# A convolution block on one core: f and its scaled copy rounded in two instructions, their lower halves made in two

## The chip, the cores and the metric

The kernel runs on one core of a Trainium2 chip. The metric is the device time of one execution in microseconds (us), median of several runs.

## What is computed

Input x has 32 images of 512 channels, 56 by 56. Cut to what matters:

```python
f = relu(einsum('nchw,oc->nohw', gn(x), W_conv) + b_conv)       # 512 -> 128 channels
g = relu(gn(x).mean((2, 3)) @ W_conv.T + b_conv)                # one number per image and channel
kern1 = ((g * wk + bk) * wck + bck)      # 5x5 taps for each image and channel
kern2 = ((g * wk2 + bk2) * wck2 + bck2)  # 3x3 taps, dilation 2
o1, o2 = depthwise(f, kern1), depthwise(f, kern2)
y = concat([einsum(o1, W_fuse) + b_fuse, einsum(o2, W_fuse) + b_fuse])   # 2 x 256 channels
return x + y
```

gn is a group norm over 32 groups of 16 channels.

## The kernel before

An image is worked through in seven groups of eight rows (`GROUPS`, index j; g = 7n + j counts them over all images). Each group is one step. Since the taps are linear in `g` of the formula above (a number for each image and channel, `gain` in the kernel; below g is a group's number), the depthwise convolution of f is one with fixed taps on f plus one on gain x f. So the kernel keeps a pair, f and gf = gain x f, cut into seven 8x8 tiles: `f_pair` is [128, 7 tiles, 2, 64] in fp32, of the two the first is f. The pair is split into a rounded fp16 part and the fp16 remainder, `fp[:, 0, :]` and `fp[:, 1, :]` (896 elements each), a DMA on SyncE's queue transposes both in one transfer from `fp` into one of three slots of `ft`, and TensorE multiplies `ft` by band matrices (the taps) into `even_bank` and `odd_bank`.

One step of TensorE (`step` in the tensor block): wait until the transpose of group g has landed (`t_done`), `bands` into `even_bank` and `odd_bank`, the 1x1 convolution `conv_in` of group g + 2 into `f_bank`, `fuse` of group g into `y_banks` (it waits for `ol_ready`, the remainder of the band sums), then the last `bands` of the step. Every product is made three times (high by high, high by low, low by high).

What ScalarE does in a step, in the order written: two of four roundings of x (`round_x`, L521) for group g + 3, `round_band` of `even_bank` and of `odd_bank` (L545), two more roundings of x, then for the group g + 2 `make_f` (L530, from `f_bank`), `make_gf` (L535), once an image the rounding of the new weights (L508), and `round_f` (L542). `round_f(g)` waits until gf is there (`gf_ready`) and the transpose of the group before has left `fp` (`t_done` at 16 g).

GpSimd makes in each step the remainders `x_lo` of four channel blocks (`split_x`, L386) and then that of the pair (`rest_of_f`, L393), which waits for `fh_ready` and for `t_done`; once an image the remainder of the new weights stands ahead of it (L412). VectorE makes the remainders `o_lo` of the band sums (L763), adds y to x (L773), and takes the statistics of later images (L657). The pair's remainder of the very first group is VectorE's too (L754). SyncE's queue issues in each step the transpose of group g + 2 (after `fl_ready`), a store and a load of 896 KB.

`fp` is a single buffer: rounding, remainder and transpose of a group must be over before the next group's rounding starts. At the start, before the loop, the groups 0 and 1 go through make_f, make_gf and round_f, and TensorE runs matmuls without use (`keep_busy`) until the first transpose has landed.

Of the kernel before, what the change touches and what calls it, by code (L numbers as in the profile page):

```python
# [5 lines left out]
ALU = mybir.AluOpType  # L6
ACT = mybir.ActivationFunctionType
# [23 lines left out]
TILES = W // TILE_COLS  # L31
# [41 lines left out]
def build(nc, x, w_conv, b_conv, wk, bk, wck, bck, wk2, bk2, wck2, bck2, w_fuse, b_fuse, out):  # L73
# [3 lines left out]
    with ExitStack() as ctx:  # L77
# [14 lines left out]
        f_pair = sb("f_pair", [P, TILES, 2, TILE])  # L92

        fp = sb("fp", [P, 2, TILES * 2 * TILE], F16)
# [73 lines left out]
            return b[:, 0:2 * BAND].rearrange("p (k n) -> p k n", k=2)  # L168

        y_halves = y_banks[:, :].rearrange("p (h k n) -> p h k n", h=2, k=2)  # L170
        f_all = f_pair[:, :, :, :].rearrange("p q a m -> p (q a m)")

        first_loaded = [sem(f"first_loaded{k}") for k in range(GROUPS)]

# [47 lines left out]
        f_ready = sem("f_ready")  # L222
        gf_ready = sem("gf_ready")
        fh_ready = sem("fh_ready")
        fl_ready = sem("fl_ready")
# [130 lines left out]
        def _(pool):  # L356
# [30 lines left out]
                                       x_hi[:, s, t, 0:CHUNK].bitcast(F32), ALU.subtract).then_inc(xl_ready, 1)  # L387

            def rest_of_f(g):
                pool.wait_ge(fh_ready, g + 1)  # L390
                if not isinstance(g, int) or g > 0:
                    pool.wait_ge(t_done, 16 * g)
                pool.tensor_tensor(fp[:, 1, :], f_all, fp[:, 0, :], ALU.subtract).then_inc(fl_ready, 1)  # L393

            def split_shift(n):

# [48 lines left out]
            for at, a0, b0, T, k in ((0, 0, T1, T1, s), (T1, 2 * T1, 2 * T1 + T2, T2, s + 2)):  # L445
                pool.tensor_scalar(tap_coef[:, 1, at:at + T], taps[:, a0:a0 + T], taps[:, k:k + 1], None, ALU.mult)
                ins = pool.tensor_scalar(tap_coef[:, 0, at:at + T], taps[:, b0:b0 + T], taps[:, k:k + 1],
                                         taps[:, k + 1:k + 2], ALU.mult, ALU.add)
# [5 lines left out]
            for k, width in enumerate((K1, K2)):  # L454
                for row in range(width):
                    at = k * T1 + row * width
                    ins = pool.tensor_copy(tap_rows[k][:, width - 1 - row, :], tap_half[:, at:at + width])
# [38 lines left out]
        def _(act):  # L496
# [27 lines left out]
            def make_f(g):  # L524
                act.wait_ge(f_done, g + 1)
                if not isinstance(g, int) or g > 0:
                    act.wait_ge(fl_ready, g)
                by_rows = f_bank[:, 0:CHUNK].rearrange("p (r q c) -> p q r c", q=TILES, c=TILE_COLS)
                by_tiles = f_pair[:, :, 0, :].rearrange("p q (r c) -> p q r c", c=TILE_COLS)
                nc.scalar.activation(by_tiles, by_rows, ACT.Relu,  # L530
                                     bias=bias_f[:, 0:1], scale=f_scale[:, 0:1]).then_inc(f_ready, 1)

            def make_gf(g):
                act.wait_ge(f_ready, g + 1)
                nc.scalar.activation(f_pair[:, :, 1, :], f_pair[:, :, 0, :], ACT.Copy,  # L535
                                     scale=gain[:, 0:1]).then_inc(gf_ready, 1)

            def round_f(g):
                act.wait_ge(gf_ready, g + 1)
                if not isinstance(g, int) or g > 0:  # L540
                    act.wait_ge(t_done, 16 * g)
                nc.scalar.activation(fp[:, 0, :], f_all, ACT.Copy).then_inc(fh_ready, 1)  # L542

            def round_band(b, to):
                nc.scalar.activation(o_hi[:, :, to, :], band_columns(b), ACT.Copy,  # L545
# [2 lines left out]
            def step(n, j, here, there, final=False):  # L548
                g = group_no(n, j)
                lead, rounds = g + CONV_LEAD, not (final and j + ROUND_LEAD >= GROUPS)  # L550
                convs = not (final and j + CONV_LEAD >= GROUPS)
                at = ahead(j, ROUND_LEAD, here, there)
                if rounds:

                    if j + ROUND_LEAD >= GROUPS:
                        act.wait_ge(x_loaded[j + ROUND_LEAD - GROUPS], loads_of(n + 1))
                    round_x(j + ROUND_LEAD, at, (0, 1))
                act.wait_ge(even_done, g + 1)
                round_band(even_bank, EVEN)
                if j == NORM_FROM and not final:  # L560
                    square_deviations(n + 1)
                act.wait_ge(odd_done, g + 1)
                round_band(odd_bank, ODD)
                if rounds:
                    round_x(j + ROUND_LEAD, at, (2,))
                    if j == NORM_FROM and not final:
                        root(n + 1)
                    round_x(j + ROUND_LEAD, at, (3,))
                if convs:
                    if j + CONV_LEAD == GROUPS:  # L570
                        image_biases(lead, n + 1)
                    make_f(lead)
                    make_gf(lead)
                    if j == NORM_FROM and not final:
                        round_weights(n + 1)
                    round_f(lead)

            def image(n, final):
                here, there = act.snap(slot(n)), act.snap(slot(n + 1))
# [39 lines left out]
            act.wait_ge(scales_ready, 1)  # L619
            image_biases(0, 0)  # L620
            make_f(0)
            make_gf(0)
            round_f(0)
            act.wait_ge(first_loaded[2], 16)
            round_x(2, 2 * CHUNK, range(CT))
            make_f(1)
            make_gf(1)
            round_f(1)
            with act.Fori(0, N - 1) as n:
                image(n, False)  # L630
            image(N - 1, True)
# [7 lines left out]
        def _(dve):  # L639
# [64 lines left out]
            for j in range(1, GROUPS):  # L704
                dve.wait_ge(first_loaded[j], 16)
                ins = channel_stats(j * CHUNK, j)
# [43 lines left out]
            dve.wait_ge(x_loaded[0], loads_of(1))  # L750
            channel_stats(HW, 0, (0, 1))

            dve.wait_ge(fh_ready, 1)
            nc.vector.tensor_tensor(fp[:, 1, :], f_all, fp[:, 0, :], ALU.subtract).then_inc(fl_ready, 1)  # L754
            dve.wait_ge(bands2_ready, 1)

            link(nc.vector.tensor_scalar(band_hi[:, :, :], band_f32[:, :, :], tap_scale[:, 0:1], None, ALU.mult))
# [247 lines left out]
```

## Time and profile before

| what | us |
|---|---|
| median of 3 runs | 1738.57 |
| lowest and highest | 1736.51, 1738.71 |
| the profiled execution | 1736.14 |
| its span, first to last instruction | 1734.4 |
| busy in it: TensorE, GpSimd, VectorE, ScalarE | 1700.6, 1422.7, 1368.0, 1268.2 |

Busy time is the union of an engine's instructions. PE is TensorE's matmuls, PEld its weight loads, DVE VectorE, ACT ScalarE, POOL GpSimd, SP SyncE; a q behind the name is the engine's queue. An arrow and a name in brackets behind a row tell how long the engine was idle before it and what ended that. L542 is line 542 of the kernel before; the kernel after has a few lines more, so its numbers are shifted.

### The profile page before, as it was taken

The page shows a single profiled execution, that of the slowest core. Times are in us where ns is not written, and L with a number is a line of the kernel's source. Part 1 is how long each engine was busy: PE and PEld are TensorE (multiplying, and loading weights), DVE is VectorE, ACT ScalarE, POOL GpSimd, SP SyncE. Part 2 cuts the span into 40 slices and gives each one's busy share as a digit, 9 for nine tenths or more (in the row PEclk, how much of TensorE's full clock was granted, in tenths as well). Part 3 has the DMA queues.
Part 4 walks back from the last instruction along what each step waited for, and adds up shares of the span by engine and source line. Part 5 has one row for each costly group of instructions (what it writes and reads, how often), then busy time and mean ns, then how long its engine had stood idle before and what let it go on. Part 6 is the DMA issues. An engine that isn't in the chain of part 4 may idle for free.

```text
span 1734.4 us, 56745 instructions
## 1 busy us (share of the span) xinstructions
PE 1700.6 (98%) x19679; PEld 1572.1 (91%) x19679; DVE 1368.0 (79%) x2376; ACT 1268.2 (73%) x2188; POOL 1422.7 (82%) x1342
## 2 busy tenths in 40 slices
PE   5999999999999999999999999999999999999997
PEld 4889999999999999999999999999999999999997
DVE  7778888778878788888788888788887787887864
ACT  3667777777777777777777777777777777777774
POOL 7778888888888888888888888888888888888883
PEclk9999999999999999999999999999999999999999
DMA  8799999999999999999999999999999999999976
GB/s 296 181 287 304 305 301 307 314 304 304 304 302 308 315 301 307 302 307 314 302 306 302 305 301 315 305 305 302 304 305 314 305 302 306 302 308 314 299 203 201
DMA packets 646547, 514.49 MB, mean 297 GB/s; under 512 B 416768, under 2 KB 646400, under 8 KB 646528
## 3 DMA queue, kind: packets, MB, share of 16 engines
q1 hardware_dynamic: 645664, 513.86, 100.5%
q10 hardware_dynamic: 864, 0.40, 0.1%
q8 instruction: 10, 0.16, 0.0%
q14 instruction: 9, 0.07, 0.0%
HBM read 205.92 MB, written 205.52 MB: 237 GB/s over the span
## 4 chain that ended last, share of the span: by engine, by line
PE 92%; DMA 3%; POOL 1%; ACT 1%; SPq 1%; DVE 1%; issue 0%; DVEq 0%; POOLq 0%; ACTq 0%
PE f_bank L843 11%; PE f_bank L845 10%; PE f_bank L844 10%; PE y_banks L843 10%; PE y_banks L844 10%; PE y_banks L845 10%; PE even_bank L905 7%; PE even_bank L907 7%; PE even_bank L906 7%; PE odd_bank L906 3%; PE odd_bank L907 3%; PE odd_bank L905 3%; DMA ft<-fp 2%; DMA x_ring<-in_x_dram 2%; POOL fp L393 1%; PE y_banks L952 1%
## 5 line engine op out<-in xcount | busy, mean ns | idle before, releaser
L386 POOL TENSOR_TENSOR x_lo<-x_ring,x_hi 128x448 fp32r<-128x448 f32 x896 | 930.0, 1070 | 4.5 <-ACT x_hi L521 4.4
L657 DVE BATCH_NORM_STATS2 stats<-x_ring 128x6 f32 (+1 forms) x896 | 510.3, 615 | 224.7 <-DMA x_ring<-in_x_dram 223.9
L393 POOL TENSOR_TENSOR fp<-f_pair,fp 128x896 f16<-128x896 f32 x223 | 423.5, 1899 | 253.3 <-ACT fp L542 253.3
L773 DVE SCALAR_TENSOR_TENSOR x_ring<-y_banks,bfuse,x_ring 128x896 f32 (+3 forms) x512 | 513.1, 1018 | 41.2 <-PE y_banks L845 40.8
L521 ACT ACTIVATE x_hi<-x_ring 128x448 fp32r (+1 forms) x896 | 465.8, 566 | 0.0
L905 PE MATMUL even_bank<-band_hi,ft 128*128 128x96 f16 (+3 forms) x3136 | 385.9, 202 | 2.9 <-DMA ft<-fp 1.7
L907 PE MATMUL even_bank<-band_hi,ft 128*128 128x96 f16 (+3 forms) x3136 | 386.5, 201 | 0.0
L906 PE MATMUL even_bank<-band_lo,ft 128*128 128x96 f16 (+3 forms) x3136 | 386.2, 202 | 0.0
L843 PE MATMUL f_bank<-x_hi,wn_hi 128*128 128x448 f32 (+1 forms) x896 | 348.2, 389 | 2.6 <-ACT f_pair L530 1.4
L905 PEld LDWEIGHTS even_bank<-band_hi,ft 128*128 128x128 f16 x3136 | 296.7, 98 | 50.5 <-issue 46.1
L845 PE MATMUL f_bank<-x_hi,wn_lo 128*128 128x448 f32 (+1 forms) x896 | 328.6, 367 | 0.0
L844 PE MATMUL f_bank<-x_lo,wn_hi 128*128 128x448 f32 (+1 forms) x896 | 328.3, 366 | 0.0
L843 PE MATMUL y_banks<-o_hi,wfuse_hi 128*128 128x448 f32 x896 | 327.3, 365 | 0.4 <-DVE o_lo L763 0.3
L844 PE MATMUL y_banks<-o_lo,wfuse_hi 128*128 128x448 f32 x896 | 326.4, 364 | 0.0
L845 PE MATMUL y_banks<-o_hi,wfuse_lo 128*128 128x448 f32 x896 | 325.8, 364 | 0.0
L907 PEld LDWEIGHTS even_bank<-band_hi,ft 128*128 128x128 f16 x3136 | 300.2, 98 | 0.6
L906 PEld LDWEIGHTS even_bank<-band_lo,ft 128*128 128x128 f16 x3136 | 300.1, 98 | 0.0
L542 ACT ACTIVATE fp<-f_pair 128x896 f16<-128x896 f32 x224 | 212.5, 949 | 104.3 <-DMA ft<-fp 102.2
L530 ACT ACTIVATE f_pair<-f_bank,bias_f,f_scale 128x448 f32<-128x448 f32 x224 | 162.4, 725 | 153.1 <-PE f_bank L845 151.8
L907 PE MATMUL odd_bank<-band_hi,ft 128*128 128x96 f16 (+1 forms) x1568 | 211.8, 204 | 0.0
L906 PE MATMUL odd_bank<-band_lo,ft 128*128 128x96 f16 (+1 forms) x1568 | 210.1, 204 | 0.0
L905 PE MATMUL odd_bank<-band_hi,ft 128*128 128x96 f16 (+1 forms) x1568 | 208.4, 204 | 0.0
(122 smaller groups left out, 2548.0 us busy)
## 6 DMA issues: line engine op xcount, KB each, us to landing
x_ring<-in_x_dram SPq DMA_DIRECT2D x224, 896.0 KB, 6.3
out_dram<-x_ring SPq DMA_DIRECT2D x223, 896.0 KB, 4.9
ft<-fp SPq DMA_TRANSPOSE x224, 4.1
out_dram<-x_ring SPq DMA_DIRECT2D x2, 336.0 KB, 4.6
wconv_raw<-in_L_conv_W_conv_dram ACTq DMA_DIRECT2D x1, 256.0 KB
out_dram<-x_ring SPq DMA_DIRECT2D x1, 224.0 KB, 4.5
wfuse_raw<-in_L_conv_W_fuse_dram ACTq DMA_DIRECT2D x1, 128.0 KB
taps_row<-in_L_conv_wck_dram ACTq DMA_DIRECT2D x2, 0.0 KB
```

Source lines behind the costliest of these rows:

```text
L386: pool.tensor_tensor(x_lo[:, s, t, 0:CHUNK], x_ring[:, t, bass.ds(at, CHUNK)], x_hi[:, s, t, 0:CHUNK].bitcast(F32), ALU.subtract).then_inc ...
L393: pool.tensor_tensor(fp[:, 1, :], f_all, fp[:, 0, :], ALU.subtract).then_inc(fl_ready, 1)
L521: nc.scalar.activation(x_hi[:, small_slot(j), t, 0:CHUNK], x_ring[:, t, bass.ds(at, CHUNK)], ACT.Copy).then_inc(xh_ready, 1)
L542: nc.scalar.activation(fp[:, 0, :], f_all, ACT.Copy).then_inc(fh_ready, 1)
L657: ins = nc.vector.bn_stats(stats[:, t, bass.ds(BN * k, BN)], x_ring[:, t, bass.ds(at, CHUNK)])
L773: ins = nc.vector.scalar_tensor_tensor(xs, y_halves[:, h, :, lo:hi], bfuse[:, h:h + 1], xs, ALU.add, ALU.add)
L843: nc.tensor.matmul(dst, w[0], m[0], start=start, stop=False)
L844: nc.tensor.matmul(dst, w[0], m[1], start=False, stop=False)
L845: return nc.tensor.matmul(dst, w[1], m[0], start=False, stop=stop)
L905: nc.tensor.matmul(dst, fh, bh, start=fresh and q == 0, stop=False, skip_group_check=True)
L906: nc.tensor.matmul(dst, fh, bl, start=False, stop=False, skip_group_check=True)
L907: ins = nc.tensor.matmul(dst, fl, bh, start=False, stop=q == order[-1], skip_group_check=True)
```

## The change

The rounding of the pair is split by a (0 is f, 1 is gf): `round_f` rounds f's seven tiles as soon as f and the buffer are there, and the new `round_gf` rounds those of gf; each raises `fh_ready` by one, so that it counts to two in a group. GpSimd's `rest_of_f` becomes two instructions, each of which waits for its rounding; the second one signals SyncE. The same is done on VectorE for the first group. In the loop both roundings stand where the one stood, behind `make_gf`; before the loop `round_f` stands ahead of `make_gf`.

```diff
-        f_all = f_pair[:, :, :, :].rearrange("p q a m -> p (q a m)")
+        fp_parts = fp[:, :, :].rearrange("p b (q a m) -> p b q a m", q=TILES, a=2)
...
             def rest_of_f(g):
-                pool.wait_ge(fh_ready, g + 1)
                 if not isinstance(g, int) or g > 0:
                     pool.wait_ge(t_done, 16 * g)
-                pool.tensor_tensor(fp[:, 1, :], f_all, fp[:, 0, :], ALU.subtract).then_inc(fl_ready, 1)
+                for a in range(2):
+                    pool.wait_ge(fh_ready, 2 * g + a + 1)
+                    ins = pool.tensor_tensor(fp_parts[:, 1, :, a, :], f_pair[:, :, a, :], fp_parts[:, 0, :, a, :],
+                                             ALU.subtract)
+                ins.then_inc(fl_ready, 1)
...
             def round_f(g):
-                act.wait_ge(gf_ready, g + 1)
+                act.wait_ge(f_ready, g + 1)
                 if not isinstance(g, int) or g > 0:
                     act.wait_ge(t_done, 16 * g)
-                nc.scalar.activation(fp[:, 0, :], f_all, ACT.Copy).then_inc(fh_ready, 1)
+                nc.scalar.activation(fp_parts[:, 0, :, 0, :], f_pair[:, :, 0, :], ACT.Copy).then_inc(fh_ready, 1)
+
+            def round_gf(g):
+
+                act.wait_ge(gf_ready, g + 1)
+                nc.scalar.activation(fp_parts[:, 0, :, 1, :], f_pair[:, :, 1, :], ACT.Copy).then_inc(fh_ready, 1)
...
                     round_f(lead)
+                    round_gf(lead)
...
             make_f(1)
+            round_f(1)
             make_gf(1)
-            round_f(1)
+            round_gf(1)
```

ScalarE ahead of the loop, from the first group's f to the loop's first rounding of x; before:

```order
28 L530 ACTIVATE f_pair<-f_bank,bias_f,f_scale 128x7x64
29 L535 ACTIVATE f_pair<-f_pair,gain 128x7x64
30 L542 ACTIVATE fp<-f_pair 128x896
31 L521 ACTIVATE x_hi<-x_ring 128x448 x4
32 L530 ACTIVATE f_pair<-f_bank,bias_f,f_scale 128x7x64
33 L535 ACTIVATE f_pair<-f_pair,gain 128x7x64
34 L542 ACTIVATE fp<-f_pair 128x896
35 L629 UNCONDITIONAL_BRANCH
36 L629 ISA
37 L521 ACTIVATE x_hi<-x_ring 128x448
```

and now:

```order
28 L533 ACTIVATE f_pair<-f_bank,bias_f,f_scale 128x7x64
29 L545 ACTIVATE fp<-f_pair 128x7x64
30 L538 ACTIVATE f_pair<-f_pair,gain 128x7x64
31 L550 ACTIVATE fp<-f_pair 128x7x64
32 L524 ACTIVATE x_hi<-x_ring 128x448 x4
33 L533 ACTIVATE f_pair<-f_bank,bias_f,f_scale 128x7x64
34 L545 ACTIVATE fp<-f_pair 128x7x64
35 L538 ACTIVATE f_pair<-f_pair,gain 128x7x64
36 L550 ACTIVATE fp<-f_pair 128x7x64
37 L640 UNCONDITIONAL_BRANCH
```

The rounding of f (L545) has moved ahead of the scaled copy (L538) for both groups, and that of gf (L550) stands behind it.

ScalarE in a step of the loop, with its waits; before:

```order
53 L530 ACTIVATE f_pair<-f_bank,bias_f,f_scale 128x7x64 [waits fl_ready]
54 L535 ACTIVATE f_pair<-f_pair,gain 128x7x64 [waits f_ready]
55 L541 REGISTER_ALU [waits gf_ready]
56 L542 ACTIVATE fp<-f_pair 128x896 [waits t_done]
57 L521 ISA
58 L521 ACTIVATE x_hi<-x_ring 128x448
```

and now:

```order
55 L533 ACTIVATE f_pair<-f_bank,bias_f,f_scale 128x7x64 [waits fl_ready]
56 L538 ACTIVATE f_pair<-f_pair,gain 128x7x64 [waits f_ready]
57 L544 REGISTER_ALU [waits f_ready]
58 L545 ACTIVATE fp<-f_pair 128x7x64 [waits t_done]
59 L550 ACTIVATE fp<-f_pair 128x7x64 [waits gf_ready]
60 L524 ISA
61 L524 ACTIVATE x_hi<-x_ring 128x448
```

Both roundings stand behind the scaled copy; the first carries the wait for the transpose.

GpSimd in the same step, behind the last remainder of x; before:

```order
82 L386 TENSOR_TENSOR x_lo<-x_ring,x_hi 128x448
83 L392 ISA [waits fh_ready]
84 L393 TENSOR_TENSOR fp<-f_pair,fp 128x896 [waits t_done]
85 L385 ISA
86 L386 ISA [waits xh_ready]
87 L386 TENSOR_TENSOR x_lo<-x_ring,x_hi 128x448
```

and now:

```order
83 L386 TENSOR_TENSOR x_lo<-x_ring,x_hi 128x448
84 L391 ISA
85 L393 ISA [waits t_done]
86 L394 TENSOR_TENSOR fp<-f_pair,fp 128x7x64 [waits fh_ready]
87 L393 REGISTER_ALU
88 L394 TENSOR_TENSOR fp<-f_pair,fp 128x7x64 [waits fh_ready]
89 L385 ISA
```

One remainder of 896 elements has become two of 448, each with its own wait for `fh_ready`.

## Rows read from the trace of the kernel before

**Rows 1.** The page, busy time, share of the span and instructions of each engine.

```profile
PE 1700.6 (98%) x19679; PEld 1572.1 (91%) x19679; DVE 1368.0 (79%) x2376; ACT 1268.2 (73%) x2188; POOL 1422.7 (82%) x1342
```

**Rows 2.** Stretches: length, busy PE, PEld, DVE, ACT, POOL, clock, DMA share, GB/s.

```profile
60.00:97.00 37.00, 33.99 (x372) 30.72 (x370) 26.65 (x49) 24.28 (x45) 27.95 (x27) 1.00 0.86 230
135.00:1710.00 1575.00, 1575.00 (x18387) 1459.57 (x18386) 1255.09 (x2156) 1184.00 (x2036) 1316.80 (x1196) 1.00 1.02 301
```

**Rows 3.** Timeline: start, us, engine, line, what, [idle before]; ScalarE, GpSimd, SyncE's queue, VectorE.

```profile
768.10 0.93 ACT L542 ACTIVATE fp<-f_pair 128x896 f16<-128x896 f32 x1
...
804.85 0.95 ACT L542 ACTIVATE fp<-f_pair 128x896 f16<-128x896 f32 x1 [0.46 <-DMA ft<-fp]
805.71 1.03 ACT L521 ACTIVATE x_hi<-x_ring 128x448 fp32r x2
...
812.09 0.95 ACT L542 ACTIVATE fp<-f_pair 128x896 f16<-128x896 f32 x1 [0.15 <-DMA ft<-fp]
...
820.57 0.94 ACT L542 ACTIVATE fp<-f_pair 128x896 f16<-128x896 f32 x1
...
805.97 1.89 POOL L393 TENSOR_TENSOR fp<-f_pair,fp 128x896 f16<-128x896 f32 x1 [1.32 <-ACT fp L542]
...
808.02 1.52 SPq L294 DMA_TRANSPOSE ft<-fp  x1
...
801.11 0.68 DVE L763 SCALAR_TENSOR_TENSOR o_lo<-odd_bank,o_scale,o_hi 128x448 fp32r<-128x448 f32 x1 [0.17 <-ACT o_hi L545]
```

**Rows 4.** The same timeline, TensorE: a fuse, and the first bands of two steps.

```profile
802.76 0.37 PE L843 MATMUL y_banks<-o_hi,wfuse_hi 128*128 128x448 f32 x1
...
806.10 0.20 PE L905 MATMUL even_bank<-band_hi,ft 128*128 128x80 f16 x1
...
813.59 0.20 PE L905 MATMUL even_bank<-band_hi,ft 128*128 128x80 f16 x1
```

**Rows 5.** Waits from 135 to 1710 us: total, times, longest.

```profile
POOL fp L393 <- ACT fp L542: 231.4, 180, 1.5
...
ACT fp L542 <- DMA ft<-fp: 84.2, 163, 0.9
```

**Rows 6.** Groups of instructions of the whole span, shapes apart: busy, mean ns, idle before.

```profile
L386 POOL TENSOR_TENSOR x_lo<-x_ring,x_hi 128x448 fp32r<-128x448 f32 x896 | 930.0, 1070 | 4.5 <-ACT x_hi L521 4.4
...
L521 ACT ACTIVATE x_hi<-x_ring 128x448 fp32r x868 | 451.6, 565 | 0.0
...
L535 ACT ACTIVATE f_pair<-f_pair,gain 128x448 f32<-128x448 f32 x224 | 150.5, 672 | 7.3
```

**Rows 7.** Timeline of the start: ScalarE, VectorE, GpSimd.

```profile
40.49 0.67 ACT L535 ACTIVATE f_pair<-f_pair,gain 128x448 f32<-128x448 f32 x1
43.56 0.95 ACT L542 ACTIVATE fp<-f_pair 128x896 f16<-128x896 f32 x1 [2.40 <-DMA ft<-fp]
...
38.00 1.09 DVE L754 TENSOR_TENSOR fp<-f_pair,fp 128x896 f16<-128x896 f32 x1 [0.20 <-ACT fp L542]
...
46.77 0.68 DVE L763 SCALAR_TENSOR_TENSOR o_lo<-odd_bank,o_scale,o_hi 128x448 fp32r<-128x448 f32 x1
...
37.35 0.26 POOL L486 TENSOR_TENSOR band_f<-band_f,band_term 128x36 f32<-128x36 f32 x1
...
38.17 1.04 POOL L486 TENSOR_TENSOR band_f<-band_f,band_term 128x36 f32<-128x36 f32 x1
```

**Rows 8.** The same timeline, TensorE: its first fuse, and three waits.

```profile
47.58 0.47 PE L843 MATMUL y_banks<-o_hi,wfuse_hi 128*128 128x448 f32 x1
...
66.56 0.21 PE L905 MATMUL even_bank<-band_hi,ft 128*128 128x80 f16 x1 [0.37 <-DMA ft<-fp]
...
85.42 0.44 PE L843 MATMUL f_bank<-x_hi,wn_hi 128*128 128x450 f32 x1 [1.14 <-POOL wn_lo L412]
...
92.97 0.21 PE L905 MATMUL even_bank<-band_hi,ft 128*128 128x80 f16 x1 [1.14 <-DMA ft<-fp]
```

More of the change, by code:

```diff
@@ L621, in _ @@
             make_f(0)
+            round_f(0)
             make_gf(0)
-            round_f(0)
+            round_gf(0)
             act.wait_ge(first_loaded[2], 16)
@@ L751, in _ @@
             channel_stats(HW, 0, (0, 1))
-            dve.wait_ge(fh_ready, 1)
-            nc.vector.tensor_tensor(fp[:, 1, :], f_all, fp[:, 0, :], ALU.subtract).then_inc(fl_ready, 1)
+            for a in range(2):
+                dve.wait_ge(fh_ready, a + 1)
+                ins = nc.vector.tensor_tensor(fp_parts[:, 1, :, a, :], f_pair[:, :, a, :], fp_parts[:, 0, :, a, :],
+                                              ALU.subtract)
+            ins.then_inc(fl_ready, 1)
             dve.wait_ge(bands2_ready, 1)
```

## Prediction

> **What bounds the kernel now.** I read the busy shares first, then TensorE's busy time by stretches of the span, then who waits for whom in the loop, and last the order in time of one image and of the start.
>
> TensorE is busy 98% of the span and no other engine over 82% [rows 1]. By stretches it is plainer: from 135 to 1710 us TensorE is busy 1575.00 of 1575.00 us, at granted clock 1.00, while VectorE, ScalarE and GpSimd have 320, 391 and 258 us to spare [rows 2]. Between 60 and 97 us it lacks 37.00 - 33.99 = 3.01 us. The change touches no matmul, so in the loop it can save nothing; it can only lose, if f's transposed halves come too late. Outside the loop at most those 3 us can come back.
>
> The path that could become the bound is a ring through the single buffer `fp`. Landing of one transpose, rounding on ScalarE (L542), remainder on GpSimd (L393), issue and landing of the next transpose. Around 805 us: rounding starts at 804.85 when the transpose before it has landed, GpSimd starts at 805.97, SyncE issues at 808.02, and the next landing releases L542 at 812.09 [rows 3]. That is 3.17 us from rounding to issue, 4.07 us in flight, 7.24 us in all, against a mean TensorE step of about 7.5 us (52.5 us for an image's seven steps: L542 after the weights' rounding stands at 768.10 and again at 820.57). The ring is faster by only 0.25 us, and once an image it starts afresh late, behind the weights (768.10: no wait for a transpose before it).
>
> How much room each landing has is in the same rows: the landings at 804.85 and 812.09 are used by TensorE's `even_bank` matmuls from 806.10 and 813.59, so 1.25 and 1.50 us later [rows 3, 4]. They are the fifth and the sixth landing after the fresh start at 768.10, so a ring longer by d would have eaten 5d and 6d. Both give the same limit: **d = 0.25 us per step**. In all the loop the longest wait of L542 for a landing was 0.9 us [rows 5].
>
> **The change in the loop.** ScalarE: one rounding of 896 elements a partition, 0.95 us, becomes two of 448. The nearest row is the same engine's Copy of 448 elements, 565 ns on its own [rows 6], and two in a row take 1.03 us [rows 3], so the second begins 0.46 us after the first. The new form reads and writes runs of 64 elements; the scaled copy L535 has these runs on both sides and takes 672 ns [rows 6], but with a scale from memory. So 0.57 to 0.67 for a half, I take 0.57, being the nearer operation: 1.03 us for both, ScalarE's queue 0.1 us a step longer (0.3 at the upper end). Behind them stand x_hi and o_hi; ScalarE is busy 75% in the loop [rows 2]. `o_lo`, made from o_hi, ends at 801.79 in one step, and the fuse matmuls that read it start at 802.76 [rows 3, 4]: 0.97 us of room hides 0.1 to 0.3.
>
> GpSimd: 896 elements take 1.89 us [rows 3], 448 elements of x_lo 1.07 us [rows 6]. A line through both gives 0.25 us fixed and 1.83 ns an element, thus two halves 2.14 us, bounds 1.89 (split free) and 2.5 (runs of 64 dearer by a sixth). But the first half may start when the first rounding is done, and GpSimd is idle then: it waited 231 us in 180 steps for L542 [rows 5]. So after a landing: 0.57 rounding, 0.17 to GpSimd's start (805.97 less 804.85 + 0.95), 2.14 for the halves, 0.15 to the issue, 3.03 us against 3.17. **d = -0.14 us**, the ring becomes shorter; with the low ends -0.38, with the high ends 0.67 + 0.17 + 2.5 + 0.15 = 3.49, so +0.32. In the one step an image where GpSimd comes late from the new weights' remainder, both roundings are long done and the split costs its full 0.25 us once; four shorter turns follow, and at the fifth landing the sum is 0.25 - 4 x 0.14 = -0.3 us. SyncE still gets one signal, from the second half, so its queue and the x loads and stores in it are moved only by these tenths. The added waits of ScalarE and GpSimd hit signals that are there already. Price of the loop: **0**.
>
> **The start.** Here the order changes too: round_f now stands ahead of make_gf. For g = 0 nothing is waited for but f: make_f, half, scaled copy, half instead of make_f, copy, whole; ScalarE is 0.1 us later at the end, VectorE's remainder (1.09 us whole [rows 7]) gets its first half earlier, so the first transpose goes out 0.1 us earlier, bounds 0.3 earlier and 0.3 later. For g = 1 round_f waits for the first transpose (L542 waited 2.40 us until 43.56), and make_gf, which was done before that wait (40.49 to 41.16 [rows 7]), is now queued behind it. After the landing ScalarE runs 0.46 + 0.70 + 0.46 = 1.6 us where it ran 0.86 (950 ns less the overlap), 0.7 us more, and x_hi and both o_hi of step 0 come behind it. The remainder o_lo ended at 47.45 and TensorE's first fuse matmul began at 47.58 [rows 7, 8], so there is no room: TensorE is **0.7 us later** at 48 us. The transpose of g = 1 itself goes out as before, since GpSimd has its first half while gf is made.
>
> Then it is paid back. TensorE waited 0.37 us for a landing until 66.56, 1.14 us for the weights' remainder until 85.42 and 1.14 us for a landing until 92.97 [rows 8]. At 66 us the ring has gained 2 to 3 times 0.14, TensorE comes at its own pace, 0.7 - 0.37 = 0.3 us later than before. The weights' chain starts from a load that stands behind the transposes in SyncE's queue, so it comes 0 to 0.5 us earlier, and the landing before 92.97 likewise, less GpSimd's 0.25 us. That wipes out the 0.7 us and leaves about 0.3 us: **start -0.3 us**, bounds -3.0 (all of TensorE's idle time there gone) and +0.7 (nothing paid back), +1.0 with the late first transpose.
>
> A remark on VectorE and GpSimd at the start. The 36-element GpSimd add that takes 0.26 us took 1.04 us at 38.17, just as VectorE's L754 ran from 38.00 for 1.09 us [rows 7]. The Trainium skill ("SBUF — State Buffer", section "SBUF: two separate sides") says that an instruction of VectorE with two SBUF inputs and one of GpSimd exclude each other for the whole instruction, whichever starts first; by that rule, with which this row agrees, each of VectorE's two halves may wait for a GpSimd instruction of 0.3 to 0.4 us, the first transpose goes out 0.2 us later instead of 0.1 earlier, and the sum for the start would be 0.0 instead of -0.3.
>
> **Sum.** The profiled execution took 1736.14 us, its span 1734.4 and 1.7 around it. 1736.14 + 0 - 0.3 = 1735.8. It lies 2.4 us under the median of the runs, 1738.57, and near their lowest, 1736.51; by the median the sum would be 1738.3. I take a value between, 1737.5.
>
> **Rivals.** First, slower: the ring outgrows TensorE. For: room of only 0.25 us a step, and a new GpSimd form whose price no row shows for runs of 64. Against: additions of 36 elements in short runs take 0.26 us [rows 7], less than the line's fixed part and slope give (0.32), so short runs look free. It decides when a half of L393 takes over 1.24 us (0.57 + 0.17 + 2.48 + 0.15 + 0.05 between them = 3.42). At 1.40 us a half, d is 0.57, six steps lose 3.4 us an image less the 1.5 us of room, 1.9 us in 31 images: +60 us, about 1797. Chance 0.04; a loss of 4 to 20 us from a d just past the limit is in it.
>
> Second, faster: the shorter ring and the earlier load remove nearly all idle time of TensorE from 60 to 97 us, 3.0 us, and the 0.7 us of the start doesn't show: 1738.57 - 3.0 = 1735.6, and with 0.6 us of luck in the runs it counts as faster by 0.2%. For: each of these waits ends in the ring or in a load behind it. Against: the weights' wait hangs on statistics of a load that is still in flight, which the change doesn't touch. Chance 0.03.
>
> Third, the change doesn't do what it says: GpSimd's halves are "each behind its rounding", but nothing of it becomes early. For: in the loop round_f still stands behind make_gf, so only the rounding itself is split, and SyncE gets its signal from the second half alone. Against: GpSimd sits idle when the first rounding ends [rows 5]. Were its first half to start only after both roundings, the ring would be 1.03 + 0.17 + 2.14 + 0.15 = 3.49 us from rounding to issue, d = 0.32, and an image lost 6 x 0.32 - 1.5 = 0.4 us: +13 us, 1751. Chance 0.01.
>
> **How the numbers follow.** A measurement of this kernel can tell about 0.2%, 3.5 us, from no change (the three runs span 2.2 us). My forecast with its small shifts has 0.92, the first rival 0.04, the second 0.03, the third 0.01. So faster 0.03, within 0.2% 0.92, slower 0.05. The range holds the scatter of the runs from 1736.1 (the profiled one) to 1738.7, widened by 1.9 us below for the second rival's side and by 2.3 us above for the start's +1.0 and for a d just past the limit: 1734.2 to 1741.0.
>
> **What would show it.** TensorE busy for the whole of 135 to 1710 us again; halves of about 0.57 us on ScalarE and 1.05 on GpSimd; from rounding to issue about 3.0 us; the mean wait of ScalarE for a landing smaller; TensorE's first fuse matmul near 48.3 us, and waits near 85 and 93 us shorter. Wrong it is if GpSimd's half takes over 1.24 us, or `even_bank` matmuls wait for transposes in the loop.

## The result, and the profile after

The changed kernel takes 1754.3 us (median of 6 runs, 1753.31 to 1760.57) against 1737.1 us for the kernel before, measured along with it. The ratio is 1.0108, 95% interval 1.0089 to 1.0126 (the quotient of the two medians is 1.0099). The profiled execution is the longest of the six, 1760.57 us, its span 1758.8.

The pieces that the change touches, in the page's groups of the changed kernel (line, engine, operation, shapes, count, busy us, mean ns, idle before and its releaser; L394 answers to L393 of [rows 3], L545 to L542, and L386 and L524 to [rows 6]):

```profile
L386 POOL TENSOR_TENSOR x_lo<-x_ring,x_hi 128x448 fp32r<-128x448 f32 x896 | 929.6, 1068 | 14.9 <-ACT x_hi L524 14.4
...
L394 POOL TENSOR_TENSOR fp<-f_pair,fp 128x448 f16<-128x448 f32 x446 | 455.6, 1043 | 210.1 <-ACT fp L545 210.1
...
L524 ACT ACTIVATE x_hi<-x_ring 128x448 fp32r (+1 forms) x896 | 465.9, 566 | 0.0
...
L545 ACT ACTIVATE fp<-f_pair 128x448 f16<-128x448 f32 x224 | 128.3, 573 | 118.7 <-DMA ft<-fp 118.0
```

A half costs 0.57 us on ScalarE and 1.04 on GpSimd. The timeline of the changed kernel around 803 us, answering to [rows 3]:

```profile
802.99 0.58 ACT L545 ACTIVATE fp<-f_pair 128x448 f16<-128x448 f32 x1 [0.49 <-DMA ft<-fp]
803.48 0.56 ACT L550 ACTIVATE fp<-f_pair 128x448 f16<-128x448 f32 x1
...
803.65 2.04 POOL L394 TENSOR_TENSOR fp<-f_pair,fp 128x448 f16<-128x448 f32 x2 [0.79 <-ACT fp L545]
...
805.93 1.52 SPq L294 DMA_TRANSPOSE ft<-fp  x1
```

From rounding to issue it is 805.93 - 802.99 = 2.94 us where it was 3.17. This part of the ring became shorter, as forecast, and the kernel slower. Where TensorE lost its time, by stretches and by its waits in the loop (answering to [rows 2] and [rows 5]):

```profile
60.00:97.00 37.00, 35.48 (x380) 32.10 (x377) 27.80 (x51) 25.92 (x51) 29.84 (x33) 1.00 0.88 234
...
135.00:1710.00 1575.00, 1561.81 (x18108) 1435.95 (x18107) 1248.64 (x2137) 1168.16 (x2214) 1328.22 (x1385) 1.00 1.01 298
```

```profile
DVE stats L668 <- DMA x_ring<-in_x_dram: 216.4, 145, 3.5
...
ACT fp L545 <- DMA ft<-fp: 104.5, 134, 2.8
...
PEld small_bank L880 <- ACT dev L506: 18.4, 29, 1.9
...
PE small_bank L880 <- ACT dev L506: 9.6, 10, 1.5
...
PE even_bank L919 <- DMA ft<-fp: 3.2, 5, 1.0
```

The start gained: 35.48 us busy of 37 in place of 33.99. In the loop TensorE now stands idle for 13.2 us. Most of it (9.6 us) is neither a transpose nor anything that the prediction looked at. It is the wait of L880, the second small matmul of the norm, which averages the squared deviations and stands in the middle of `conv_in` in step 4 of every image (`between` in `conv_in`). Its input comes from a chain of small instructions: VectorE copies the group means (`grp`) and subtracts (`dev`, L689; L678 before), ScalarE squares (L506), TensorE multiplies. Before the change L866, the same matmul, never waited from 135 us on. Put side by side matmul by matmul, the changed kernel is 1.6 us ahead at 93 us and 24.4 behind at the end; of the 26 us between, 15 were lost ahead of and between the norm's small matmuls, 5 at `even_bank`. About 3.4 us more are clock: after the waits of 1.0 and 1.5 us near 553 and 558 us the granted clock is 0.51, the 1.2 GHz level, for 3.4 us, and once more at 938 us; each of the two stretches costs half its length. The last 3 us are spread over other matmuls. (The 26 us are more than the 13.2 us of idle time, because a matmul that follows the one before it later than at TensorE's usual pace, or runs at the lower clock, still counts as busy.)

```profile
559.70:563.10 3.40, 3.40 (x10) 3.07 (x11) 2.82 (x11) 2.09 (x6) 2.48 (x4) 0.51 1.10 315
```

One bad image, in the changed kernel's timeline, SyncE's queue, VectorE, GpSimd, ScalarE and TensorE:

```profile
540.37 2.47 SPq L294 DMA_TRANSPOSE ft<-fp  x1
543.39 0.39 SPq L302 DMA_DIRECT2D out_dram<-x_ring  x1
544.26 0.39 SPq L312 DMA_DIRECT2D x_ring<-in_x_dram  x1
548.54 3.27 SPq L294 DMA_TRANSPOSE ft<-fp  x1
552.36 0.39 SPq L302 DMA_DIRECT2D out_dram<-x_ring  x1
553.28 0.39 SPq L312 DMA_DIRECT2D x_ring<-in_x_dram  x1
...
552.94 2.21 DVE L668 BATCH_NORM_STATS2 stats<-x_ring 128x6 f32 x4 [3.33 <-DMA x_ring<-in_x_dram]
...
556.06 2.14 DVE L787 SCALAR_TENSOR_TENSOR x_ring<-y_banks,bfuse,x_ring 128x896 f32 x2
558.12 0.15 DVE L687 COPY grp<-small_bank 128x8 f32<-128x8 f32 x1
558.30 0.83 DVE L689 TENSOR_TENSOR dev<-chan,grp 128x4 f32<-128x4 f32 x1
...
557.01 2.10 POOL L386 TENSOR_TENSOR x_lo<-x_ring,x_hi 128x448 fp32r<-128x448 f32 x2
...
559.16 0.20 ACT L506 ACTIVATE dev<-dev 128x4 f32<-128x4 f32 x1 [2.31 <-DVE dev L689]
...
559.42 0.40 PE L880 MATMUL small_bank<-dev,group_avg 128*128 128x4 f32 x2 [1.51 <-ACT dev L506]
```

The same place before, around 815 us:

```profile
810.59 2.21 DVE L657 BATCH_NORM_STATS2 stats<-x_ring 128x6 f32 x4 [1.23 <-DMA x_ring<-in_x_dram]
...
815.76 0.15 DVE L676 COPY grp<-small_bank 128x8 f32<-128x8 f32 x1
815.95 0.28 DVE L678 TENSOR_TENSOR dev<-chan,grp 128x4 f32<-128x4 f32 x1
...
815.07 2.08 POOL L386 TENSOR_TENSOR x_lo<-x_ring,x_hi 128x448 fp32r<-128x448 f32 x2
...
816.26 0.21 ACT L503 ACTIVATE dev<-dev 128x4 f32<-128x4 f32 x1 [0.98 <-DVE dev L678]
...
816.83 0.28 PE L866 MATMUL small_bank<-dev,group_avg 128*128 128x4 f32 x2
```

Two things differ. **First, SyncE.** It needed 1.5 us to issue a transpose before, and now 2.5 to 3.3 us here; store and load stand behind it, the load's statistics come late (3.33 us of waiting), and with them everything that VectorE has to do before `dev`. What the long issues have in common is a load far from landing: in the changed kernel, from 135 us on, 34 transposes were issued with 2.8 us or more left until the load before them had landed, and 33 of them took SyncE over 1.7 us; of the 52 issued with under 2.2 us left, or with no load in flight, 2 did, both in the last 50 us of the kernel. **Second, dev.** A subtraction of four elements takes 0.83 us in place of 0.28. It ends at 559.13, and GpSimd's pair of x_lo ends at 559.11. Also in images in which nothing is late it is long now:

```profile
501.21 2.08 POOL L386 TENSOR_TENSOR x_lo<-x_ring,x_hi 128x448 fp32r<-128x448 f32 x2
...
502.62 0.69 DVE L689 TENSOR_TENSOR dev<-chan,grp 128x4 f32<-128x4 f32 x1
```

It ends at 503.31, GpSimd's pair at 503.29. Before, the pair had begun 0.88 us ahead of dev, so dev waited for the end of the pair's first instruction, 0.28 us; now GpSimd is earlier, the pair has begun 1.41 us ahead, and dev has to wait for the end of the second. How much room that chain had can be read too. Where TensorE waits, L880 starts 0.26 us after ScalarE's square (559.42 - 559.16). Before, the square began at 816.26, so L866 could have run at 816.52, and ran at 816.83: 0.3 us of room, of which dev's growth by 0.4 takes all, in every image. In an image in which nothing else is late, TensorE then loses only about 0.1 us.

So the theory for the experiments was: the loss comes from the shorter ring, not from the split instructions, by (a) transposes issued so close behind the load that SyncE's queue is held up, and (b) GpSimd's new place in time against VectorE, which makes `dev` long. The rivals: the extra instructions cost by themselves; the new order of the start; the length of the ring alone, a change of which makes transposes late for `even_bank`, as in the prediction.

### The profile page after: what moved, and what is told of

It reads as the page before. It is cut to its first block, busy times and chain, and to the rows that moved or that the text cites. A ratio compares the mean times of both kernels' runs of the same rounds, so it can differ in the third digit from the quotient of the medians.

```text
span 1758.8 us, 57627 instructions
## 1 busy us (share of the span) xinstructions
PE 1711.5 (97%) x19679; PEld 1571.0 (89%) x19679; DVE 1376.3 (78%) x2377; ACT 1272.0 (72%) x2412; POOL 1456.6 (83%) x1565
## 4 chain that ended last, share of the span: by engine, by line
PE 54%; DMA 21%; ACT 6%; DVE 5%; POOL 5%; issue 5%; SPq 3%; ACTq 0%; POOLq 0%; DVEq 0%
DMA ft<-fp 14%; DMA x_ring<-in_x_dram 6%; PE f_bank L857 6%; PE y_banks L857 6%; PE y_banks L858 6%; PE y_banks L859 6%; PE f_bank L859 6%; PE f_bank L858 6%; POOL fp L394 4%; PE even_bank L919 4%; PE even_bank L921 4%; PE even_bank L920 4%; ACT x_hi L524 2%; PE odd_bank L921 2%; PE odd_bank L920 2%
## 5 line engine op out<-in xcount | busy, mean ns | idle before, releaser
L386 POOL TENSOR_TENSOR x_lo<-x_ring,x_hi 128x448 fp32r<-128x448 f32 x896 | 929.6, 1068 | 14.9 <-ACT x_hi L524 14.4
L394 POOL TENSOR_TENSOR fp<-f_pair,fp 128x448 f16<-128x448 f32 x446 | 455.6, 1043 | 210.1 <-ACT fp L545 210.1
L524 ACT ACTIVATE x_hi<-x_ring 128x448 fp32r (+1 forms) x896 | 465.9, 566 | 0.0
L545 ACT ACTIVATE fp<-f_pair 128x448 f16<-128x448 f32 x224 | 128.3, 573 | 118.7 <-DMA ft<-fp 118.0
```

Source lines behind the costliest of these rows:

```text
L386: pool.tensor_tensor(x_lo[:, s, t, 0:CHUNK], x_ring[:, t, bass.ds(at, CHUNK)], x_hi[:, s, t, 0:CHUNK].bitcast(F32), ALU.subtract).then_inc ...
L394: ins = pool.tensor_tensor(fp_parts[:, 1, :, a, :], f_pair[:, :, a, :], fp_parts[:, 0, :, a, :], ALU.subtract)
L524: nc.scalar.activation(x_hi[:, small_slot(j), t, 0:CHUNK], x_ring[:, t, bass.ds(at, CHUNK)], ACT.Copy).then_inc(xh_ready, 1)
```

## Experiments

Each was measured together with the kernel before; its own ratio to that is given. "Issue" is the time from the start of f's rounding to SyncE's transpose, median from 135 us on; 3.17 to 3.19 before, 2.87 in the changed kernel. "Held up" counts, of 211 transposes from 135 us on, those whose issue took SyncE over 1.7 us: 8 before, 85 in the changed kernel.

**Only the rounding split.** ScalarE as changed, one remainder behind both roundings.

```diff
             def rest_of_f(g):
-                for a in range(2):
-                    pool.wait_ge(fh_ready, 2 * g + a + 1)
-                    ins = pool.tensor_tensor(fp_parts[:, 1, :, a, :], ...)
-                ins.then_inc(fl_ready, 1)
+                pool.wait_ge(fh_ready, 2 * g + 2)
+                pool.tensor_tensor(fp[:, 1, :], f_all, fp[:, 0, :], ALU.subtract).then_inc(fl_ready, 1)
```

> ScalarE's two roundings stay, GpSimd makes one remainder of 896 behind both. From the first rounding to the issue of the transpose it should take 1.03 + 0.17 + 1.89 + 0.15 = 3.24 us, as before the change (3.17), where the changed kernel has about 2.95. Theory (the shorter ring issues each transpose too close behind the load, whose transfer is still in flight; SyncE's issue then takes over 2 us and pushes store and load): the time returns to 1737 +- 2, SyncE's transposes issue in 1.53 us all through. Rival (the extra ScalarE instruction is what costs): stays at 1750 or more.

Measured: 1741.39 us, ratio 1.0018 (1.0008 to 1.0027), 2.4 us above the expected range. Issue 3.19 us, 13 held up. All but 3 us of the loss is gone with ScalarE's extra instruction in place. ScalarE's instruction is not the cause of the rest; the 3 us are not explained.

**Only the remainder split.** The kernel before, with two halves on GpSimd behind the one rounding.

```diff
             def rest_of_f(g):
...
-                pool.tensor_tensor(fp[:, 1, :], f_all, fp[:, 0, :], ALU.subtract).then_inc(fl_ready, 1)
+                for a in range(2):
+                    ins = pool.tensor_tensor(fp_parts[:, 1, :, a, :], f_pair[:, :, a, :],
+                                             fp_parts[:, 0, :, a, :], ALU.subtract)
+                ins.then_inc(fl_ready, 1)
```

> The kernel before with GpSimd's remainder alone in two halves, both behind the one rounding: 0.95 + 0.17 + 2.05 + 0.15 = 3.32 us from rounding to issue, d = +0.15 us against before, still inside the 0.25 us that the prediction worked out. Theory of the short ring: 1737 +- 2. Rival (GpSimd's extra instruction, or its more frequent claims on what it shares with VectorE, costs the time): 1750 or more. Were the limit of 0.25 us wrong, the time would be above 1740 with TensorE's even_bank matmuls waiting for transposes.

Measured: 1768.94 us, ratio 1.0171 (1.0154 to 1.0188): the expectation missed by 31 us. Issue 3.33 us, 2 held up. The waits of TensorE tell what the limit is:

```profile
DVE stats L661 <- DMA x_ring<-in_x_dram: 260.9, 148, 2.5
...
PEld small_bank L870 <- ACT dev L507: 31.5, 30, 1.4
...
PE small_bank L870 <- ACT dev L507: 20.1, 30, 1.0
```

No transpose is late for `even_bank` in the loop. With a ring longer by 0.15 us a turn the loads stand further back in each turn, and after five or six turns the statistics that the norm needs end 0.9 us later than before against TensorE's pace, and L870 is 0.8 us late, in each of the 30 images. `dev` is longer here too, 0.64 us in the median where it was 0.30. The prediction's limit of 0.25 us per turn holds for `even_bank` alone. For the norm's chain, whose 0.3 us of room must last for five or six turns, it is about 0.05 us (an estimate).

**The old start.** The changed kernel, with make_f and make_gf ahead of both roundings before the loop.

```diff
             make_f(1)
-            round_f(1)
             make_gf(1)
+            round_f(1)
             round_gf(1)
```

> The changed kernel with the old order ahead of the loop (make_f, make_gf, then both roundings). Theory of the short ring: the loop is unchanged, so 1752 +- 4. Rival (the new order of the start puts the loop into a bad phase that it never leaves): 1737 +- 2.

Measured: 1751.23 us, ratio 1.0078 (1.0057 to 1.0098), 88 held up. 13 of the 17 us stay; they are the loop's. Whether the other 4 belong to the order of the start is open, as the two intervals overlap.

**A shorter ring with less work.** The kernel before; GpSimd's remainder covers six of seven tiles in the loop.

```diff
-                pool.tensor_tensor(fp[:, 1, :], f_all, fp[:, 0, :], ALU.subtract).then_inc(fl_ready, 1)
+                part = 6 * 2 * TILE
+                pool.tensor_tensor(fp[:, 1, 0:part], f_all[:, 0:part], fp[:, 0, 0:part],
+                                   ALU.subtract).then_inc(fl_ready, 1)
```

> The kernel before, one rounding, but in the loop GpSimd's remainder covers six of the seven tiles (the seventh is left as the first group made it, which leaves out that part of the computation). It is about 0.27 us shorter, so the ring is 0.27 us shorter with no more instructions than before. Theory of the short ring: slower than before though work was taken out, 1750 or more, with transposes issuing in over 2 us. Rival (it is the extra instructions): 1736 +- 2.

Measured: 1751.92 us, ratio 1.0079 (1.0054 to 1.0103). Issue 2.94 us, 38 held up, where the expectation had them all over 2 us. No instruction was added, one was made shorter, and the kernel is 14 us slower. That settles it against the extra instructions. Here `dev` is longest (ns, minimum, median, maximum) and TensorE waits for it in all 29 images of the loop, 0.35 us beyond its usual pace in the median, 10 us in all:

```profile
L680 DVE TENSOR_TENSOR dev<-chan,grp x32: 163/994/1005, 26.9 to 1668.1; 128x4 f32<-128x4 f32 x32
```

**A delay on SyncE.** The changed kernel, with four more semaphore increments ahead of each transpose.

```diff
                 sp.wait_ge(fl_ready, g + 1)
-                sp.sem_inc(sp_paced, 1)
+                for _ in range(5):
+                    sp.sem_inc(sp_paced, 1)
```

> The changed kernel with four more semaphore increments on SyncE ahead of each transpose, some 0.2 to 0.4 us, so that from rounding to issue it takes 3.1 to 3.25 us again in the median (2.87 in the changed kernel, 3.19 before). Theory (time against ring length has a narrow minimum at the old length): 1737 to 1741. Rival (the split instructions cost by themselves): stays near 1753 or more. If the delay comes out longer than before's ring by 0.1, the wait for the norm's deviations should appear in every image as with the longer ring (+25 us).

Measured: 1764.64 us, ratio 1.013 (1.0113 to 1.0147). Issue 3.17 us as before, 24 held up: the median length is restored, the time is not; it lies 24 us above the expected range. The delay stands behind GpSimd, so GpSimd still runs as early against VectorE as in the changed kernel, and dev takes 0.85 us in the median; and the turn behind the new weights, in which the split costs its full time, is now longer than before by the delay too. The last statistics before dev end 0.4 us later than in the kernel before. How much each has of the 24 us was not separated.

**dev without the wait, short ring.** The kernel with the six tiles, and dev's second input from PSUM, where the group means are made, in place of their SBUF copy.

```diff
-                nc.vector.tensor_tensor(dev[:, :], chan[:, :, 0], grp[:, :, 0], ALU.subtract).then_inc(dev_ready, 1)
+                nc.vector.tensor_tensor(dev[:, :], chan[:, :, 0],
+                                        small_bank[:, 0:2 * CT].rearrange("p (t s) -> p t s", s=2)[:, :, 0],
+                                        ALU.subtract).then_inc(dev_ready, 1)
```

> The kernel with six of seven tiles in GpSimd's remainder (1751.9 us), and VectorE's dev reads the group mean from the PSUM bank in place of its SBUF copy, so that only one of its inputs is in SBUF. Theory (dev takes 0.99 us in the median there, against 0.30 before, because it waits for GpSimd's x_lo to end, and TensorE waits 0.35 us an image for it in 29 images): dev falls to 0.2 us, these 29 waits go, 10 us come back, 1741 to 1743. Rival (dev's length is of no account, the load chain sets the time): 1752. Part of the computation is left out as in the run it is made from.

Measured: 1739.15 us, ratio 0.9993 (0.998 to 1.0007). dev is 0.16 us in all 32 images:

```profile
L680 DVE TENSOR_TENSOR dev<-chan,small_bank x32: 157/157/159, 26.7 to 1657.4; 128x4 f32<-128x4 f32 x32
```

By the ratios all that this kernel had lost came back (1.0079 to 0.9993), 12.8 us by the medians, a little more than the 10 worked out. With one input in SBUF dev no longer waits for GpSimd. The Trainium skill ("SBUF — State Buffer", section "SBUF: two separate sides") names exactly this pair, an instruction of VectorE with two SBUF inputs and one of GpSimd that reads SBUF, as excluding each other for a whole instruction. These traces agree: where dev was long, it ended within 0.02 us of the end of GpSimd's instruction.

**Load ahead of store.** SyncE's queue with load and store exchanged, once on the kernel with the longer ring, once on the changed kernel.

```diff
-                    store(*before)
                     if plain or 0 < g - 1 < CHUNKS - AHEAD:
                         load_ahead(*before)
+                    store(*before)
```

> The kernel with one rounding and two remainders behind it (1768.9 us), with load and store exchanged in SyncE's queue, the load right behind the transpose. Theory (the longer ring makes each load late, the load's statistics make VectorE late for the norm's deviations, and TensorE waits 0.83 us an image for these): loads are issued 1 us earlier and land earlier still, the waits go, 1736 to 1739. Rival (ring length itself, transposes late for even_bank, or GpSimd's second instruction): 1765 or more.

> The changed kernel with load and store exchanged in SyncE's queue. Theory: the late loads are what makes 11 images wait for the norm's deviations; they go, and with the shorter ring the start keeps its gain: 1735 to 1738. If the exchange only moves the collision (the transpose then runs into the store in flight, its issue still takes over 2 us), the time stays at 1745 to 1753. The rival that the split itself costs expects 1753.

Measured: 1975.77 us, ratio 1.1354 (1.1335 to 1.1373), and 1959.69 us, ratio 1.125 (1.1231 to 1.1269). Both expectations missed by over 200 us; for the first, its rival ("1765 or more", transposes late for `even_bank`) holds. What the exchange did is in SyncE's queue (timeline of the changed kernel with it):

```profile
797.81 3.49 SPq L294 DMA_TRANSPOSE ft<-fp  x1
802.55 0.39 SPq L312 DMA_DIRECT2D x_ring<-in_x_dram  x1
803.48 0.39 SPq L302 DMA_DIRECT2D out_dram<-x_ring  x1
806.70 3.16 SPq L294 DMA_TRANSPOSE ft<-fp  x1
```

and in TensorE's waits:

```profile
PE even_bank L919 <- DMA ft<-fp: 167.9, 182, 1.7
```

The load has to wait until the store issued a turn before it has landed, and both then come so late that nearly every transpose meets them in flight: 205 of 212 are held up (3.1 us in the mean), the ring grows to 8.9 us (806.70 - 797.81) and TensorE waits in every step. As a cure it failed. As an experiment it shows the hold-up at full size: here SyncE's issue is 1.6 us longer in each turn, about what the ring has grown by (from 7.24 us), and the ring sets the kernel's time.

**dev from PSUM in the changed kernel.** The same edit as above.

> The changed kernel with dev's second input read from the PSUM bank. dev should fall from 0.69 to 0.16 us. Theory (two causes: dev's length takes 0.53 us of the room of the norm's chain in every image, and late loads from transposes that collide with the load in flight do the rest in 11 images): the small regular waits go and each long one is 0.5 us shorter, 5 to 10 us come back, 1744 to 1749. If the lock alone were the cause, 1736; if loads alone, 1753.

Measured: 1740.04 us (12 runs, 1735.41 to 1748.6), ratio 1.0023 (1.0011 to 1.0035). 14 us of the 17 came back, more than the 5 to 10 expected. 75 transposes are still held up, but in the profiled execution (1737.54 us) TensorE waits for the norm 1.3 us in all instead of 9.6:

```profile
PE small_bank L882 <- ACT dev L506: 1.3, 2, 0.8
```

**dev from PSUM in the kernel before.**

> The kernel before with dev's second input read from PSUM. Its chain had 0.26 us of room and no image waited, so theory says no change: 1737 to 1739, by 0.0 to 1 us at most better. Rival (dev's length also costs before): 1734 or less.

Measured: 1735.37 us (11 runs), ratio 0.9991 (0.9982 to 1.0), 1.8 us below the kernel before where at most 1 was expected. The best median of all, but the interval touches 1: no difference that can be relied on.

**dev from PSUM with the longer ring.**

> The kernel with one rounding and two remainders behind it (1768.9 us; every image waits 0.83 us, dev takes 0.65 us there), dev from PSUM. Theory: 0.49 us of the wait goes in each of 30 images, 15 us, 1753 to 1756. Rival (the late loads set it alone): 1768.

Measured: 1762.47 us, ratio 1.0141 (1.0127 to 1.0156). 6.5 us came back by the medians, 5 by the ratios, not 15. dev is 0.16 us, and yet TensorE still waits in 25 images:

```profile
PE small_bank L872 <- ACT dev L507: 11.1, 25, 0.8
```

With the longer ring the lateness comes with the loads. Whatever is saved behind them lets TensorE run up to them sooner, and part of the wait comes back: against TensorE's pace the statistics end 0.2 us later here than without the edit. That the rest of the missing 9 us has this reason is not shown. Late loads and a long dev are two causes, and which one matters depends on the ring.

**A lighter load.** The changed kernel, with loads of three of four channel blocks.

```diff
+                part = CT if isinstance(k, int) and k == 0 else CT - 1
-                sp.dma_start(x_ring[:, :, bass.ds((m % RING) * CHUNK, CHUNK)],
+                sp.dma_start(x_ring[:, 0:part, bass.ds((m % RING) * CHUNK, CHUNK)],
```

> The changed kernel with loads of three of the four channel blocks in all but the first one of the loop (the fourth block keeps older values, which leaves out that part of the data), the load is 672 in place of 896 KB and over sooner. Theory (a transpose issued while the load's transfer is still queued takes over 2 us to issue and makes store and load late): transposes issue in 1.53 us all through, no image waits more than a few hundredths us for the deviations, 1735 to 1738. Rival (the split instructions themselves, or dev's length alone): 1745 to 1753.

Measured: 1737.15 us, ratio 1.0002 (0.9993 to 1.0011). 2 transposes held up, and TensorE is busy in the loop without a gap:

```profile
135.00:1710.00 1575.00, 1575.00 (x18349) 1453.66 (x18347) 1271.78 (x2145) 1185.99 (x2240) 1347.74 (x1402) 1.00 0.95 271
```

dev still takes 0.69 us here. With both split instructions, the short ring and the long dev all in place, the loss is gone from the total once the loads are not late. It is not gone from the loop: a matmul that starts a little late shows no idle time, but the weight load ahead of it does.

```profile
PEld small_bank L881 <- ACT dev L507: 7.4, 29, 0.3
```

Side by side with the kernel before, this one is 4.0 us ahead at 135 us and loses 4.5 in the loop, 4.0 of them at the norm's small matmuls, 0.14 us an image. That is what the long dev costs by itself here, and the lead of the start hides it. The run does not say whether that is because transposes are not held up or because a smaller load lands sooner anyway: the norm's statistics come 1.0 us earlier than in the changed kernel, more than the hold-up explains.

## Why the prediction was wrong

It forecast no change, 1737.5 us with 1734.2 to 1741.0, and gave slower 0.05. Measured 1754.3.

TensorE's first fuse matmul in the changed kernel, answering to [rows 8]:

```profile
47.62 0.46 PE L857 MATMUL y_banks<-o_hi,wfuse_hi 128*128 128x448 f32 x1 [0.62 <-DVE o_lo L777]
```

- **Prices of the pieces: right.** A rounding of 0.57 us, measured 0.573 and 0.561; a remainder of 1.07, measured 1.043. From rounding to issue 3.03, measured 2.94 in the step shown and 2.87 in the median. GpSimd's first half began early, as forecast, at 803.65 while the second rounding ran until 804.04 (third rival: out, and that its 1751 lies near the measured time is luck). No half took over 1.24 us (first rival's mechanism: out).
- **The start: the detour was there and did not show, and the gain was forecast too small.** From the first landing to the end of both o_hi ScalarE takes 3.7 us (42.97 to 46.70) where it took 2.9 (43.56 to 46.49), 0.8 us more, forecast 0.7. But that landing came 0.6 us earlier, where the sum had 0.1, so TensorE's first fuse matmul began at 47.62 us, 0.04 us later than before and not 0.7. The wait of 0.62 us ahead of it is no mark of the new order: two runs with the old order have it too, 0.64 (six tiles) and 0.57 (the kernel before with dev from PSUM), and the earlier landing with it, so this one is not shown to come from the change either. Between 60 and 97 us TensorE was idle 35.48 - 33.99 = 1.5 us less, and the lead at 93 us is 1.6 us, where the sum had 0.3. With the old start the lead was 1.9 us, and with only the rounding split, the ring at its old length, the kernel was 0.8 us behind: the lead comes from the shorter ring, not from the new order.
- **"Price of the loop: 0": this step failed, in three places.** (1) The room was read at one consumer, `even_bank`. The transposes stand at the head of SyncE's queue, behind them the load, behind it VectorE's statistics and the norm's chain into TensorE, and that chain had 0.3 us. "Its queue and the x loads and stores in it are moved only by these tenths" was taken as harmless, and in the turns that are held up it wasn't true: the issue alone took up to 2 us more. (2) "The ring becomes shorter" was worked out from rounding to issue, and issue and flight were taken as unchanged. A transpose that comes earlier meets a load that has further to go. 85 of 211 transposes were held up, 8 before; those landed 4.35 us after their issue in the median, up to 6.0, where 4.07 was assumed, so the way from rounding to landing is 7.26 us in the mean where it was 7.30. The sign "the mean wait of ScalarE for a landing smaller" came out the other way, 104.5 us in 134 waits where it was 84.2 in 163 [rows 5]. (3) The exclusion between VectorE and GpSimd was quoted, for the start alone. `dev`, whose row stood in the trace at 0.28 us beside 0.15 us for the copy ahead of it, was under it in every image: from 135 us on it ended each time within 0.03 us of a GpSimd instruction's end. The prediction's own sign of being wrong, `even_bank` matmuls that wait for transposes, did appear (3.2 us in 5 waits), but it is the smaller part of the loss.
- **The rivals.** None had this mechanism. The first rival had the right sign and named a ring that is too long; the run with the longer ring showed a loss at d = 0.15, below its limit of 0.25, at a place it did not name.
- **What is settled and what not.** Shown: not the extra instructions (less work, shorter ring: as slow; split rounding alone: 3 us); for the most part not the start (13 of 17 us stay with the old one); either a short dev (1740.0) or a lighter load (1737.2) takes nearly all of the loss out of the total. Side by side with the kernel before, the changed kernel loses 26 us from 135 us on, with the short dev 3.7 and with the lighter load 4.5, and their leads at the start (2.2 and 4.0 us) hide most of that. So in the changed kernel the large loss takes both, the room used up by dev and loads late in some images. In the trace 11 images of the loop wait, up to 1.7 us, all between 239 and 1258 us and mostly every second one; the others lose about 0.1 us each. Why late and early images alternate, and why none is late behind 1258 us, is not shown; for the first it can be argued that a wait of TensorE lets the queues catch up, and the next image starts with them emptied. Not tried: loads from another engine's queue, which would tell the hold-up of SyncE from the transfers themselves.

## What to carry to other kernels

Where one engine is busy all the time, room has to be read at every one of its inputs, the rare small ones too: an instruction once per image with 0.3 us of room decided here, not the ring with a wait in every step. Such room stands in no list of waits, since nothing waits while it lasts: it is the time from when an input could first be used to when it is. A queue that holds a transfer others wait for is part of their path; making the transfer earlier can be as bad as making it later, since it meets what is still in flight. And a VectorE instruction of a few elements with both inputs in SBUF can last as long as the GpSimd instruction beside it; if one input can be read from PSUM, that dependence on phase is gone.

## What the runs showed of the hardware that was not expected

- SyncE's issue of a transpose is 1.53 us in the median before. In the changed kernel it was 1.7 to 3.5 us in 33 of the 34 cases in which the load ahead had 2.8 us or more until its landing, and in none that had under 2.2 us with a load in flight. With load and store exchanged it was 2.7 and 3.1 us in the mean. What is behind it in the queue waits as long. The time since the load's issue is a poorer sign: of the 29 transposes less than 3.6 us behind it 22 were held up, but so were 63 of the other 182.
- VectorE's subtraction of 4 elements with two SBUF inputs: 0.16 to 1.0 us, ending within 0.02 us of the end of a GpSimd instruction where it was long; with one input from PSUM 0.157 to 0.159 us in all 32 images.
- With dev read from SBUF, both a shorter and a longer way from rounding to issue were slower than the one before: 2.94 us 1752, 3.19 us 1738 to 1741, 3.33 us 1769. It is no law of that length alone: the delay on SyncE has 3.17 us and takes 1765, the lighter load 2.86 us and 1737.
- Waits of TensorE of 1.0 and 1.5 us, 5 us apart, were followed by 3.4 us at a granted clock of 0.51 near 558 us, and a wait of 1.5 us with only short ones ahead of it by the same near 938 us. Pairs of 0.8 and 1.5 us near 664 and 669 us and of 0.7 and 1.5 us near 772 and 777 us were followed by a granted clock of 1.00.
